# Two loops over the row tiles put into one: the quantised FFN and the queries

### What is the reference?

```python
x = x + tanh(g_xattn[0]) * wkv(...)                                   # mixer
x = x + tanh(g_ffn[0]) * bit_ffn(layernorm(x), w1, w2)                # quantised FFN, 512 -> 2048 -> 512
x = x + tanh(g_xattn[1]) * attention(layernorm(x), ctx, Wq, bq, ...)  # 16 heads of 32
x = x + tanh(g_ffn[1]) * ternary_ffn(layernorm(x), w1, w2, w3)

def activation_quant(x):
    scale = 127.0 / clip(max(abs(x), axis=-1), EPS, None)
    return clip(round(x * scale), -128.0, 127.0) / scale
def bit_ffn(x, w1, w2):                 # both weights rounded to -1, 0, 1
    h = gelu(bitlinear(x, w1))
    return bitlinear(h, w2)             # bitlinear quantises its rows first
# attention
q = fq_sym((x @ Wq + bq) * scale)       # rounded by the largest of each head of a row
k, v = fq_sym(k), fq_sym(v)             # v by the largest of each column
```

### Which lines change?

One function, `bit_ffn_and_queries`, takes the place of `bit_ffn` and `queries_and_value_steps`. It has one loop of 24 steps, unrolled. In step n tile n enters the FFN; its output product comes in step n + 3, its update and the new row statistics in n + 4, the query product in n + 5, the rounding in n + 6 and the store in n + 7. The row factors of the second normalisation are worked out for each tile (`bn_aggr` on VectorE, a power on GpSimd) and no longer for all tiles at once. The inner product goes through three PSUM banks of 512 columns, with gelu by quarters and the turned inner layer by halves. All keys are loaded into the memory that the FFN's weights and inner layer held, so they are loaded at the end: four heads after the last inner product, twelve after the last output product. The mixer's tiles are placed in the same memory; its work is the same.

```diff
+    PH = 3
+    RAWS, TERNS, VR = 3, 2, 4
+    OUTPUT, UPDATE, PRODUCT, FINISH, STORE = 3, 4, 5, 6, 7
+    VALUE = 2
+    SIZED_BY, SIZE_SUM, ROUND_AT = 4, 4, 6
...
 # SyncE
+                if n == NT + 1:
+                    sp.wait_ge(h_summed, 4 * NT)
+                    for h in range(HEADS // 4):
+                        sp.dma_start(g.KT[:, h, :], kt_scratch[:, h, :]).then_inc(kt_in, 16)
+                if n == NT + OUTPUT:
+                    sp.wait_ge(o_summed, NT)
+                    for h in range(HEADS // 4, HEADS):
+                        sp.dma_start(g.KT[:, h, :], kt_scratch[:, h, :]).then_inc(kt_in, 16)
...
 # TensorE, in each step
+                if tile(n - 1):
+                    hidden(n - 1)
+                if tile(n - PRODUCT):
+                    query(n - PRODUCT)
+                if tile(n - 2):
+                    turn_hidden(n - 2, 0)
+                if tile(n):
+                    turn_rows(n)
+                if tile(n - OUTPUT):
+                    output(n - OUTPUT)
+                if tile(n - 2):
+                    turn_hidden(n - 2, 1)
+                if tile(n - UPDATE):
+                    turn_centered(n - UPDATE)
+                if tile(n - FINISH):
+                    turn_query(n - FINISH)
...
 # ScalarE, in each step
+                    nc.scalar.copy(XCT[:, m % 2], pXC[:]).then_inc(xct, 1)
...
+                    nc.scalar.copy(QT[:, m % GRP], pQT).then_inc(qt, 1)
+                if tile(n - 3):
+                    keep_turned_hidden(n - 3, 1)
+                if tile(n - 1):
+                    gelu(n - 1)
...
+                    nc.scalar.activation(HQ[:, m % 2, :], H[:, m % 2, :], ACT.Copy, bias=-ROUND).then_inc(hq, 1)
...
+                if ROUND_AT <= n < ROUND_AT + SLICES:
+                    shift_slice(n - ROUND_AT)
+                if tile(n - 2):
+                    keep_turned_hidden(n - 2, 0)
+                if tile(n):
...
+                    nc.scalar.copy(XT[:, n % 2], pXT).then_inc(xt, 1)
...
+                if n < SIZED_BY:
+                    for k in range(3 * n, 3 * n + 3):
+                        size(k)
+                if ROUND_AT <= n < ROUND_AT + SLICES:
+                    sign_slice(n - ROUND_AT)
...
 # build
+        g.KT = t.sb("KT", [P, HEADS, N], BF16)
+        g.W0 = g.KT[:, 0:HEADS // 2, :].rearrange("p h n -> p (h n)").bitcast(F16).rearrange("p (k n) -> p k n", k=2)
+        g.upper = g.KT[:, HEADS // 2:HEADS, :].rearrange("p h n -> p (h n)").bitcast(F32)
...
-            bit_ffn(nc, g, a["w12_1"], a["w3_1"])
+            bit_ffn_and_queries(nc, g, a["w12_1"], a["w3_1"], a["Wq"], a["bq"], a["bp"], kt_scratch, v_scratch, q_scratch, x_scratch,
+                                up_scratch, down_scratch)
```

More of the change, by code:

```diff
@@ L709, in bit_ffn @@
         x_turned, xt, h_turned, ht, ident_made = (t.sem(k) for k in ("x_turned", "xt", "h_turned", "ht", "ident_made"))
[L710 to L717, removed]
+        gain_ready, size_added, winv_step, winv_ready = (t.sem(k) for k in ("gain", "size_added", "winv_step", "winv"))
@@ L718, in bit_ffn, with tile, load_raw, load_value @@
         ln_vector, ln_scalar, ln_ready = norm_factors(nc, g, t)
         block = t.block()
-        @block.gpsimd
-        def _(pool):
-            g.before.clear()
+        by_head = lambda a: a.rearrange("p (h d) -> p h d", h=HEADS)
+        spread = lambda a: a.rearrange("p (h o) -> p h o", o=1).broadcast_to([P, HEADS, HD])
+        steps = range(NT + STORE + 1)
+        def tile(m):
+            return 0 <= m < NT
         @block.sync
         def _(sp):
[L727 to L731, removed]
+            def load_raw(i):
+                if i >= RAWS:
+                    sp.wait_ge(spent, i - RAWS + 1)
+                sp.dma_start(raw[:, i % RAWS, :], slice_of(w12, w3, i % SLICES)).then_inc(raw_in[i % RAWS], 16)
+            def load_value(m):
+                if m >= VR:
+                    sp.wait_ge(vi, m - VR + 1)
+                sp.dma_start(V[:, m % VR, :], v_scratch[m]).then_inc(v_in[m % VR], 16)
+            for i in range(RAWS):
+                load_raw(i)
+            for m in range(VR):
+                load_value(m)
+            sp.dma_start(wq[:], Wq).then_inc(wq_in, 16)
+            sp.dma_start(bias[:], bq.rearrange("(a n) -> a n", a=1).broadcast_to([P, D])).then_inc(bq_in, 16)
+            sp.wait_ge(bp_blank, 1)
+            sp.dma_start(g.bp[0:1, :], bp.rearrange("(a n) -> a n", a=1)).then_inc(bp_in, 16)
+            for n in steps:
+                if n < SIZED_BY:
+                    for i in range(3 * n + RAWS, 3 * n + RAWS + 3):
+                        load_raw(i)
+                if ROUND_AT <= n < ROUND_AT + SLICES - RAWS:
+                    load_raw(SLICES + RAWS + n - ROUND_AT)
+                if tile(n - STORE):
+                    m, r = n - STORE, (n - STORE) % GRP
+                    sp.wait_ge(qt, m + 1)
+                    for piece in range(3):
+                        sp.dma_start(q_scratch[m, :, piece * HD:(piece + 1) * HD, :],
+                                     QT[:, r].rearrange("p c r -> p (c r)")).then_inc(q_out[r], 16)
+                m = n - VALUE + VR
+                if VR <= m < NT:
+                    load_value(m)
+                if n == NT + 1:
[6 more added lines that the diff above has]
+                        sp.dma_start(g.KT[:, h, :], kt_scratch[:, h, :]).then_inc(kt_in, 16)
+                m = n - UPDATE
+                if KEPT <= m < NT:
+                    sp.wait_ge(x_done, m + 1)
+                    sp.dma_start(x_scratch[:, m - KEPT, :], g.X[:, m, :]).then_inc(x_out, 16)
+            sp.wait_ge(bp_in, 16)
+            sp.wait_ge(kt_in, HEADS * 16)
+            for r in range(GRP):
+                sp.wait_ge(q_out[r], NT // GRP * 48)
+            for i in range(TERNS):
+                sp.wait_ge(tern_out[i], SLICES // TERNS * 16)
+            sp.wait_ge(x_out, (NT - KEPT) * 16)
@@ L777, in _, with hidden @@
-            over_tiles(pe, body, SIZING + GRP)
+            def hidden(m):
+                for w in range(HID0 // D):
+                    k = 4 * m + w
+                    if w == 0:
+                        pe.wait_ge(xt, m + 1)
+                    if k >= PH:
+                        pe.wait_ge(gelu_done, k - PH + 1)
+                    for c in range(DC):
+                        ins = nc.tensor.matmul(pH[:, k % PH, :], XT[:, m % 2, c, :], W1[:, c, D * w:D * w + D],
+                                               start=(c == 0), stop=(c == DC - 1))
+                    ins.then_inc(h_summed, 1)
@@ new lines, in turn_hidden, with output @@
+            def turn_hidden(m, half):
+                pe.wait_ge(hq, m + 1)
+                if 2 * m + half:
+                    pe.wait_ge(ht, 2 * m + half)
+                for c in range(HC // 2):
+                    lo = (half * HC // 2 + c) * P
+                    ins = nc.tensor.transpose(pHT[:, c, :], HQ[:, m % 2, lo:lo + P], ident[:])
+                ins.then_inc(h_turned, 1)
+            def output(m):
+                pe.wait_ge(ht, 2 * m + 2)
+                if m:
+                    pe.wait_ge(x_done, m)
+                for c in range(HC):
+                    ins = nc.tensor.matmul(pO[:], HT[:, m % 2, c, :], W2[:, c, :], start=(c == 0), stop=(c == HC - 1))
+                ins.then_inc(o_summed, 1)
@@ new lines, in turn_rows, with turn_centered @@
+            def turn_rows(n):
+                pe.wait_ge(xq, n + 1)
+                if n:
+                    pe.wait_ge(xt, n)
+                if n >= STORE:
+                    pe.wait_ge(qt, n - STORE + 1)
+                for c in range(DC):
+                    ins = nc.tensor.transpose(pXT[:, c, :], XQ[:, n % 2, c * P:(c + 1) * P], ident[:])
+                ins.then_inc(x_turned, 1)
+            def turn_centered(m):
+                pe.wait_ge(xc, m + 1)
+                if m:
+                    pe.wait_ge(xct, m)
+                else:
+                    pe.wait_ge(vtop, 1)
+                for c in range(DC):
+                    ins = nc.tensor.transpose(pXC[:, c, :], XC[:, m % 2, c * P:(c + 1) * P], g.ident[:])
+                ins.then_inc(xc_turned, 1)
@@ new lines, in query, with turn_query @@
+            def query(m):
+                pe.wait_ge(xct, m + 1)
+                if m:
+                    pe.wait_ge(qf, m)
+                else:
+                    pe.wait_ge(wq_in, 16)
+                    pe.wait_ge(winv_step, 3)
+                for c in range(DC):
+                    ins = nc.tensor.matmul(pQ[:], XCT[:, m % 2, c, :], wq[:, c, :], start=(c == 0), stop=(c == DC - 1))
+                ins.then_inc(q_summed, 1)
+            def turn_query(m):
+                pe.wait_ge(qround, m + 1)
+                if m:
+                    pe.wait_ge(qt, m)
+                pe.wait_ge(xt, min(m + FINISH + 1, NT))
+                for c in range(DC):
```

(216 more changed lines are left out.)

374 lines of the change are left out of this document (64 added, 310 removed).

### Where does the old version spend its time?

The page is one execution under the profiler, slowest core; times in us unless marked ns, Lnnn a source line. Parts: engine busy times, 40 slices in busy tenths (PEclk is TensorE's granted clock), DMA queues, the critical chain, the costliest instruction groups (busy, mean ns, idle before and its releaser), DMA issues.

```text
span 1548.3 us, 24267 instructions
## 1 busy us (share of the span) xinstructions
PE 1167.0 (75%) x8124; PEld 569.4 (37%) x8240; DVE 1248.1 (81%) x2125; ACT 985.6 (64%) x1099; POOL 812.5 (52%) x775
## 2 busy tenths in 40 slices
PE   2888865889776537777777787788788788778896
PEld 1444432444332203333333344344344344333342
DVE  5899995779474349999999999989999989998121
ACT  3969965967366536676666676756777756767130
POOL 5445530000130027777777777866877867777320
PEclk9989977999899855766776999999999999999898
DMA  7756635200397535555555555666655665555422
GB/s 278 246 158 193 183 78 168 75 1 1 133 326 236 194 106 183 176 173 175 171 168 184 178 179 176 192 199 198 195 187 177 198 217 192 185 189 168 126 89 88
DMA packets 281626, 260.96 MB, mean 169 GB/s; under 512 B 58785, under 2 KB 225697, under 8 KB 278690
## 3 DMA queue, kind: packets, MB, share of 16 engines
q1 hardware_dynamic: 269538, 255.13, 51.5%
q10 hardware_dynamic: 11968, 4.33, 1.1%
HBM read 162.80 MB, written 96.60 MB: 168 GB/s over the span
## 4 chain that ended last, share of the span: by engine, by line
POOL 36%; issue 16%; PE 7%; DVE 3%; ACT 1%; DMA 1%; POOLq 0%; SPq 0%; DVEq 0%; ACTq 0%
POOL at_ET L1612 27%; POOL at_nbias L1603 4%; PE at_pG L1476 3%; PE at_pG L1459 2%; DVE at_SS L1516 2%; POOL at_HT L1653 2%; POOL at_ON L1621 1%; DVE at_EW L1525 1%; ACT at_E L1703 1%; PE at_pM L1423 0%; POOL at_rstd L1641 0%; POOL at_OT L1661 0%; DVE X L1562 0%; POOL at_wp L1597 0%; DMA at_wp<-in_Wp 0%
## 5 line engine op out<-in xcount | busy, mean ns | idle before, releaser
L1703 ACT ACTIVATE at_E<-at_SS,at_nbias 128x2048 uint8<-128x2048 f32 x256 | 512.6, 2002 | 263.1 <-POOL at_nbias L1603 262.5
L1516 DVE TENSOR_SCALAR_CACHE_REDUCE at_SS<-at_pS,NQS 128x1024 f32<-128x1024 f32 x512 | 633.9, 1266 | 46.7 <-PE at_pS L1387 45.4
L1612 POOL CAST at_ET<-at_EP 128x2048 f16<-128x2048 uint8 x256 | 484.1, 1891 | 13.3
L1387 PE MATMUL at_pS<-KT,at_QT 128*128 128x512 bf16 x917 | 338.3, 447 | 133.2 <-DVE at_SS L1516 99.2
L1400 PEld LDWEIGHTS at_pO<-VI,at_ET 128*128 128x128 f16 x4096 | 169.7, 100 | 268.6 <-POOL at_ET L1612 159.0
L1400 PE MATMUL at_pO<-VI,at_ET 128*128 128x32 f16 x4096 | 184.3, 181 | 76.3 <-POOL at_ET L1612 56.0
L1459 PE MATMUL at_pG<-X 128*128 128x512 f16 x704 | 199.8, 385 | 1.9 <-DVE X L1553 1.9
L1525 DVE STREAM_TRANSPOSE at_EW<-at_E 128x512 uint32<-128x512 uint32 x256 | 180.6, 706 | 8.5 <-ACT at_E L1703 8.5
L1603 POOL TENSOR_SCALAR at_nbias<-at_low 128x1 f32<-128x1 f32 x256 | 74.0, 289 | 205.3 <-DVE at_SS L1516 195.6
L1387 PEld LDWEIGHTS at_pS<-KT,at_QT 128*128 128x128 bf16 x1024 | 71.8, 101 | 200.6 <-DVE at_SS L1516 131.9
L1476 PE MATMUL at_pG<-X,at_HT 128*128 128x512 f16 x352 | 96.4, 408 | 12.8 <-DVE X L1562 8.4
(11 more groups left out here) (219 smaller groups left out, 1661.2 us busy)
## 6 DMA issues: line engine op xcount, KB each, us to landing
e_scratch<-at_EW SPq DMA_DIRECT2D x256, 256.0 KB, 2.1
at_EP<-e_scratch SPq DMA_DIRECT2D x256, 256.0 KB, 3.0
mx_raw<-in_w SPq DMA_DIRECT2D x16, 1024.0 KB, 7.2
X<-up_scratch SPq DMA_DIRECT2D x44, 256.0 KB, 3.1
X<-down_scratch SPq DMA_DIRECT2D x88, 128.0 KB, 2.7
f_raw<-in_w SPq DMA_DIRECT2D x12, 704.0 KB, 4.0
qr_raw<-in_w SPq DMA_DIRECT2D x12, 704.0 KB, 10.6
kt_scratch<-mx_KTS SPq DMA_DIRECT2D x16, 512.0 KB, 4.9
```

What stands on the lines that cost most here:

```text
L1387: ins = nc.tensor.matmul(pS[:, half, 512 * w:512 * w + 512], QT[:, i, :], g.KT[:, head_of(u), lo:lo + 512], start=True, stop=True)
L1516: nc.vector.tensor_scalar(SS[:, u % RING, half * HALF:(half + 1) * HALF], pS[:, half, :], g.NQS[:, q, h:h + 1], None, ALU.mult, ALU.min, a ...
L1612: nc.gpsimd.tensor_copy(ET[:, r].rearrange("p g k (a j) -> p g k a j", a=4), EP[:, r].bitcast(U8).rearrange("p (a g j k) -> p g k a j", a= ...
L1703: nc.scalar.activation(E[:, u % 2, :], SS[:, u % RING, :], ACT.Exp, bias=nbias[:, h:h + 1], scale=-1.0, accum_out=total[:, q % 2, h:h + 1] ...
```

### How fast was the old version?

| what | value |
|---|---|
| profiled execution | 1550.23 us |
| its span | 1548.3 us |
| busy over the span: TensorE, VectorE, ScalarE, GpSimd | 75%, 81%, 64%, 52% |
| FFN: inner product of the third tile begins | 263.72 us |
| FFN: last output product begins | 404.19 us |
| queries: first product begins | 418.12 us |
| queries: last transposes begin | 535.30 us |
| attention's first instruction | 552.80 us |

### What did the forecast say?

TensorE's 13.6 us of work, taken as 13.8 a step, was to bound the merged loop: from 270, filling 38, full steps 138, emptying 31 give 477; transfers 38; attention at about 517, 35 earlier: 1517 us, range 1500 to 1541.

### Did it help?

Run time went down by 3.2%.

The kernel after took 1500.99 us, the median of four runs (1500.29 to 1501.82); before it was 1551.03 us beside them (1546.43 to 1552.95). The ratio is 0.9682, 95% interval 0.9658 to 0.9705: 50 us faster, where 35 were forecast, and inside the range of 1500 to 1541. The profiled execution took 1501.82 us, its span is 1500.0 us.

The account below looks back on a forecast made before the run.

Parts of the forecast that it names:

- The main cause: In the FFN's loop: the queries' work laid into its steps, so attention begins at about 517 us, 35 us earlier.
- From attention to the end: Attention to the kernel's end: forecast as itself unchanged, only beginning 35 us earlier.
- the length of a full step: Merged loop: 13.6 us of TensorE work, taken as 13.8 us a step, 138 us for ten full steps.
- The query product: TensorE in a full step of the merged loop: the queries' products put at 4.3 us a tile.
- the float32 transposes: TensorE in a full step of the merged loop: put at 0.7 us a tile.
- the turned queries: TensorE in a full step of the merged loop: put at about 0.4 us a tile.
- The FFN's own work: TensorE in a full step of the merged loop: FFN matmuls and transposes put at 8.2 us a tile.
- the allowance for the engines' meeting once a step: End of each full step: engines wait for one another, so 13.8 us was taken over TensorE's 13.6.
- The filling: Loop's start: third tile's inner product moves from 263.72 to about 270 us; three filling steps take 38 us.
- Emptying and end: Loop's end: three emptying steps, 31 us; then twelve key loads at 1.3, nine stores at 1.4, with landing 38 us.
- The rival in the forecast: Merged loop: waits run round three nearly full engines, steps take 17.8 us, time 1560 us; chance of slower 0.09.

### Why was the prediction right, and where it was wrong?

**The main cause, as forecast: the queries' work rides in the FFN's steps.** In its own stage before it took 7.1 us a tile (sixteen tiles from 418.1 to 531.8 us), with TensorE busy two thirds of the time at a granted clock of 0.89. Laid into the FFN's steps it makes them 12.15 us long where they were 8.36, so it costs 3.8 us a tile: 16 x 3.3 = 53 us less, worked out, beside 50 measured. With nothing changed but the queries' work moved 16 steps later, behind the FFN, the kernel took 1543.2 us and not 1501.0; in the new loop the overlap is worth these 42 us. In that run TensorE stood 2.58 us in each FFN step, waiting for the rounded inner layer, and that is the gap which the query product fills.

**How much of the 50 us only the overlap can give is not shown.** That run keeps the new loop, whose FFN steps take 11.2 us by themselves and not 8.36, so that its last output product begins at 443.9 us and not at 404.2. Behind it, with slices and values done in the FFN's steps, the queries' part takes 97.7 us where it took 148.6. No run puts such a part behind the old FFN loop. An estimate: 404.2 + 97.7 = 502 us to attention, where the overlap gives 501.8; but in the old loop ScalarE works 6.1 of 8.36 us a step, and a slice (1.46 + 1.48 us) and the values (0.62 + 0.63) make that 10.3, some 23 us more over twelve slices. With slices and values behind the FFN the part took 129.3 us, and the sum is 533. So by these estimates a serial order begins attention at 525 to 533 us, and 19 to 28 of the 50 us would come without any overlap.

**Direction and size.** A gain of 35 us and 1517 us were forecast; 50 us and 1501.0 came, at the lower edge of the range. From attention to the end, forecast unchanged, it took 2.7 us more.

**The step that failed is the length of a full step: 13.8 us forecast, 12.15 measured**, 16.5 us over ten steps. It was a mis-sized term, not a wrong mechanism, for TensorE sets the step as forecast. The 13.6 us of TensorE's work were summed from mean busy times of a stage in which it waited and ran at clock 0.89. The query product was put at 4.3 us and takes 3.43; the float32 transposes at 0.7 and take 0.44; the turned queries at 0.4 and take 0.22. That is 1.3 us. The FFN's own work, put at 8.2, takes 8.06. The last 0.2 us are the allowance for the engines' meeting once a step, which cost TensorE nothing: ScalarE waits 0.3 us there, and TensorE's next inner product goes on meanwhile. VectorE and ScalarE were put at 12.0 and 12.2 us and work 10.5 and 11.5.

The Trainium skill, "TensorE: Matmul & The Clock Gate", section "Wait — 56ns, not 53.3ns?", gives 215.7 ns from start to start for 512 columns at 2.4 GHz. The trace agrees: 16 such matmuls of the output product take 372.75 - 369.30 = 3.45 us, 215.6 ns each, at a granted clock of 1.00.

**The filling was forecast a little short.** The third tile's inner product came at 272.05 us, not 270, and the sixth tile's at 313.13, not 308: ScalarE's three slice sizes a step stand ahead of the next gelu, and TensorE waited 3.56 us for gelu in one of the steps.

**Emptying and end came out right, the end by two errors.** The three emptying steps took 30.0 us, 31 forecast. From then to attention it was 37.2 us, 38 forecast; but a key load is issued in 0.57 us, not 1.3, and a store behind them in 2.2 us, not 1.4. The two errors cancelled, which is luck. What stands queued ahead of the stores sets that time: with the twelve loads left out the same nine stores take 9.65 us and not 19.57, and the kernel 1484.1 us. The forecast's terms add up to 515, which it rounded up to about 517.

**The rival in the forecast did not come.** Steps of 17.8 us, with waits running round from engine to engine, would have given 1560 us. The engines kept TensorE's pace: from 325 to 425 us it was busy throughout.

**Transfers are the second thing that the change moved; for the keys it is nearly a draw.** The query stage before was held by them too: with its sixteen key loads left out it took 6.7 us a step and not 8.0, and the kernel 1531.2 us and not 1551.8. In the kernel after, the twelve key loads behind the last output product cost 17 us at the end. Without key loads on both sides (all sixteen before, the late twelve after) the change gains 47 us, so the gain does not come from the keys. For slices and values it is no draw in a serial order: with the queries behind the FFN, putting the loads and the rounding of slices and values back beside them took the kernel from 1543.2 to 1572.0 us. What their new place gives under the overlap was not measured by itself.

### What carries over to other kernels?

Two loops over the same tiles that are bound by different things are worth putting into one where the work of one fits the waits of the other: sum each engine's work for a tile by its times from start to start at full clock. The largest sum is the least that a step can take: here the full step reached it (12.15 us), but without the queries the same loop took 10.8 us or more where TensorE's sum is 8.1, as it waited for the rounded inner layer. To learn what an overlap is worth, set it against the best serial order and not only against the one that was there. Look at transfers in the same way; a loop that moves 1 GB/s beside one that moves 239 is spare bandwidth, and what is left over comes back as a tail behind the last compute, here 24 us. When an experiment fills memory to stand in for a load, put the filling where no other engine can be held by it.

### What did the runs show that was not expected?

- **A filling on GpSimd held up VectorE until it ended.** While GpSimd wrote three blocks of 128x4096 words in 10.41 us, a VectorE instruction of 0.55 us took 10.59 us; beside four blocks (13.87 us) one of 0.17 us took 13.62 us. It was not let in between two blocks. The Trainium skill, "SBUF — State Buffer", section "Who interferes with whom", has the two share a pair of ports under an exclusive lock. The trace agrees that VectorE is blocked and not merely slowed, as the two ended 0.3 and 0.03 us behind GpSimd's last block; the wait here spanned several GpSimd instructions.
- **SyncE's time for one issue depends on what is queued.** A store of queries took 0.5 to 0.7 us in most steps of the loop after, about 1.8 us in the stage before, 2.2 us behind twelve key loads, and 1.1 us at the same place with these loads left out.
- **More work made a step hardly longer.** The new loop's FFN steps take 11.2 us without the queries and 12.15 with them, as the query product runs where TensorE had waited 2.58 us.
